# Layer 1 edges of a two-layer graph network: the inverse root moved from GpSimd's pow to Newton steps on VectorE, the normalisation to ScalarE

### What does this kernel compute?

```python
x = _layernorm(x + gnn0(x, node_vec1, edge_attr_4, edge_attr_8, src, dst))
x = _layernorm(x + gnn1(x, node_vec1, src, dst, edge_attr_4, edge_attr_64))

def _layernorm(x, axis=-1, eps=1e-05):
    m = jnp.mean(x, axis=axis, keepdims=True)
    v = jnp.var(x, axis=axis, keepdims=True)
    return (x - m) / jnp.sqrt(v + eps)
# gnn1, per edge (a = node_vec1)
h_s = s @ lin1_ws * a / sqrt(64);  h_v = einsum('nci,cd->ndi', v, lin1_wv) * a / sqrt(32)
hid = silu(edge_scalars @ fc_w1 / sqrt(64));  w = hid @ fc_w2 / sqrt(64)   # w1..w5
es, ev = h_s[edge_src], h_v[edge_src];  e0, e1 = edge_attr[:, :1], edge_attr[:, 1:4]
m_s1 = w1 * es * e0
m_s2 = w4 * einsum('eci,ei->ec', ev, e1) / sqrt(3)
m_v1 = (w2 * es)[:, :, None] * e1[:, None, :]
m_v2 = w3[:, :, None] * ev * e0[:, :, None]
m_v3 = w5[:, :, None] * cross(ev, e1[:, None, :]) / sqrt(2)
agg = segment_sum(concat(...), edge_dst) / 4      # then @ lin2, gate, residual
```

### What does the change do?

GpSimd no longer takes the pow. VectorE computes the inverse root of six variances (three pairs) at once, from an integer seed with three Newton steps, in three parts placed in three consecutive passes. It then forms a scale and an offset, and ScalarE applies them in four activations per pair. Because of that, y is kept in six buffers, and gathers and loads run three pairs further ahead. The edge vectors (components 0 to 3, then 1 and 2 again) are now written where the products read them by two transfers, in place of one transfer and three copies on VectorE. On TensorE the turn of x1 moves ahead of the network, and on ScalarE its copy too.

```diff
...
         keep("same", [P, PAIRS, 3, P], BF16)
         keep("src", [P, TILES], I32)
         keep("row", [P, TILES], I32)
-        keep("a_src", [P, TILES])
+        keep("a_src", [P, TILES + 2])
 
 
         keep("w0s", [P, 2 * S])
...
     idx = sb("g_idx", [P, 6, 2], I32)
     rows = sb("g_rows", [P, 6, 2], I32)
     a2 = sb("g_a2", [P, TILES])
-    half = sb("g_half", [P, 4])
-    e4 = sb("g_e4", [P, 2, 2, 4])
+    neg = sb("g_neg", [P, 6])
+    seed = sb("g_seed", [P, 6], I32)
+    sq = sb("g_sq", [P, 6])
+    t1 = sb("g_t1", [P, 6])
+    r1 = sb("g_r1", [P, 6])
+    r2 = sb("g_r2", [P, 6])
     e64 = sb("g_e64", [P, 2, 2, 64])
-    ye = sb("g_ye", [P, 2, 2, 6])
+    ye = sb("g_ye", [P, 6, 2, 6])
     al = sb("g_al", [P, 2])
-    y = sb("g_y", [P, 2, 2, FEAT])
+    y = sb("g_y", [P, 6, 2, FEAT])
     stats = sb("g_stats", [P, 2, 6])
-    mv = sb("g_mv", [P, 2, 2, 2])
-    var = sb("g_var", [P, 2, 2])
-    rstd = sb("g_rstd", [P, 2, 2])
-    ra = sb("g_ra", [P, 2])
+    mv = sb("g_mv", [P, 2, 6, 2])
+    var = sb("g_var", [P, 6])
+    rstd = sb("g_rstd", [P, 6])
+    ra = sb("g_ra", [P, 2, 3, 2])
+    off = sb("g_off", [P, 2, 3, 2])
     x1 = sb("g_x1", [P, 2, 2 * FEAT])
     xT = sb("g_xT", [P, 3 * P])
     eT = sb("g_eT", [P, P])
...
 
         def load_edges(q):
             if not first(q, 2):
-                sp.wait_ge(s["ye"], q.g - 1)
                 sp.wait_ge(s["eTp"], q.g - 1)
-            for name, to in (("edge_attr_4", e4), ("edge_attr_64", e64)):
+            for name, to, c0, n in (("edge_attr_4", ye[:, q.h6, :, 0:4], 0, 4), ("edge_attr_4", ye[:, q.h6, :, 4:6], 1, 2),
+                                    ("edge_attr_64", e64[:, q.h, :, :], 0, 64)):
                 if last(q):
                     e = 2 * (PAIRS - 1) * P
-                    sp.dma_start(to[:, q.h, 0, :], t[name][e:e + P, :]).then_inc(s[f"ein{q.h}"], 16)
-                    sp.dma_start(to[0:TAIL, q.h, 1, :], t[name][e + P:EDGES, :]).then_inc(s[f"ein{q.h}"], 16)
+                    sp.dma_start(to[:, 0, :], t[name][e:e + P, c0:c0 + n]).then_inc(s[f"ein{q.h}"], 16)
+                    sp.dma_start(to[0:TAIL, 1, :], t[name][e + P:EDGES, c0:c0 + n]).then_inc(s[f"ein{q.h}"], 16)
                 else:
-                    v = t[name][bass.ds(q.g * (2 * P), 2 * P), :].rearrange("(j p) c -> p j c", j=2)
-                    sp.dma_start(to[:, q.h, :, :], v).then_inc(s[f"ein{q.h}"], 16)
-
-        passes(sp, PAIRS, [(5, load), (3, load_edges)])
+                    v = t[name][bass.ds(q.g * (2 * P), 2 * P), c0:c0 + n].rearrange("(j p) c -> p j c", j=2)
+                    sp.dma_start(to, v).then_inc(s[f"ein{q.h}"], 16)
+
+        passes(sp, PAIRS, [(8, load), (3, load_edges)], 5)
 
     def gpsimd(pool):
-        pool.memset(half[:, :], -0.5).then_inc(s["half"], 1)
-        pool.wait_ge(s["half"], 1)
-
         def gather(j):
             def of(q):
 
...
                 pool.indirect_dma_start(agg[:, q.h, j, :], None, t["agg0"], at).then_inc(s[f"in{q.h}"], 16)
             return of
 
-        def root(q):
-
-            if q.h == 1:
-                pool.wait_ge(s["var"], q.g + 1)
-                if not first(q, 2):
-                    pool.wait_ge(s["ra"], q.g - 1)
-                pool.tensor_tensor(rstd[:, :, :], var[:, :, :], half[:, :].rearrange("p (g j) -> p g j", g=2),
-                                   ALU.pow).then_inc(s["rstd"], 1)
-
         def scatter(q):
 
             pool.wait_ge(s["rows"], q.g + 1)
...
                 pool.indirect_dma_start(t["agg1"], at, total[:, q.h, j, :], None,
                                         compute_op=ALU.add).then_inc(s[f"sc{q.h}"], 16)
 
-        passes(pool, PAIRS, [(-1, scatter), (5, gather(0)), (5, gather(1)), (4, root)])
+        passes(pool, PAIRS, [(-1, scatter), (8, gather(0)), (8, gather(1))])
 
     def tensor(pe):
         ident = k["ident"]
...
             ins.then_inc(s["xTp"], 1)
 
         def turn_edges(q):
-            pe.wait_ge(s[f"ein{q.h}"], (q.u + 1) * 32 + 32 * last(q))
+            pe.wait_ge(s[f"ein{q.h}"], (q.u + 1) * 48 + 48 * last(q))
             if not first(q, 1):
                 pe.wait_ge(s["h1"], q.g)
             plain(pe)
...
             pe.matmul(sump3[:, 0, :], eq[:, 1, :], msg[:, 1, :], start=False, stop=True)
             pe.matmul(sump3[:, 1, :], eq[:, 2, :], msg[:, 1, :], start=True, stop=True).then_inc(s["sump"], 1)
 
-        passes(pe, PAIRS, [(1, linear), (2, turn_edges), (-1, add_up), (0, turn_mid), (2, network1),
-                           (0, out), (2, turn), (2, network2)])
+        passes(pe, PAIRS, [(1, linear), (2, turn_edges), (-1, add_up), (0, turn_mid), (2, turn), (2, network1),
+                           (0, out), (2, network2)])
 
     def scalar(act):
         def turned(q):
...
                 act.wait_ge(s["sump"], q.g)
             act.copy(eq[:, :, :], k["same"][:, bass.ds(q.g, 1), :, :].rearrange("p g b e -> p (g b) e")).then_inc(s["eqs"], 1)
 
+        def norm(q):
+
+            act.wait_ge(s["off"], q.u3 + 1)
+            if not first(q, 2):
+                act.wait_ge(s["xTp"], q.g - 1)
+            for j in range(2):
+                for of, c0, n in ((0, S * j, S), (S, 2 * S + VC * j, VC)):
+                    ins = act.activation(x1[:, q.h, c0:c0 + n], y[:, q.h6, j, of:of + n], ACT.Identity,
+                                         bias=off[:, q.h6 // 3, q.h3, j:j + 1],
+                                         scale=ra[:, q.h6 // 3, q.h3, j:j + 1])
+            ins.then_inc(s["x1"], 1)
+
         def sources(q):
             if not first(q, 6):
                 act.wait_ge(s[f"in{q.h}"], (q.u - 2) * 32)
...
                 act.wait_ge(s[f"sc{q.h}"], (q.u - 2) * 32)
             act.copy(rows[:, q.h6, :], k["row"][:, bass.ds(q.g * 2, 2)]).then_inc(s["rows"], 1)
 
-        passes(act, PAIRS, [(6, sources), (1, targets), (1, weights), (2, edges_turned), (-1, summed), (0, mid_turned), (2, network),
-                            (0, scalars_out), (2, turned), (0, equal)], 5)
+        passes(act, PAIRS, [(9, sources), (1, targets), (1, weights), (2, edges_turned), (-1, summed), (0, mid_turned), (2, turned),
+                            (2, network), (3, norm), (0, scalars_out), (0, equal)], 5)
 
     def vector(dve):
-        dve.tensor_tensor(a2[:, :], k["a_src"][:, :], k["a_src"][:, :], ALU.mult).then_inc(s["a2"], 1)
+        dve.memset(k["a_src"][:, TILES:TILES + 2], 0.0)
+        dve.tensor_tensor(a2[:, :], k["a_src"][:, 0:TILES], k["a_src"][:, 0:TILES], ALU.mult).then_inc(s["a2"], 1)
         dve.wait_ge(s["a2"], 1)
 
         def layer0(q):
 
+            if not first(q, 6):
+                dve.wait_ge(s["x1"], q.g - 5)
             dve.wait_ge(s[f"in{q.h}"], (q.u + 1) * 32)
             dve.wait_ge(s[f"yin{q.h}"], (q.u + 1) * 16)
             dve.tensor_tensor(al[:, :], agg[:, q.h, :, FEAT], a2[:, bass.ds(q.g * 2, 2)], ALU.mult).then_inc(s["al"], 1)
             dve.wait_ge(s["al"], q.g + 1)
             for j in range(2):
-                ins = dve.scalar_tensor_tensor(y[:, q.h, j, :], agg[:, q.h, j, 0:FEAT], al[:, j:j + 1],
+                ins = dve.scalar_tensor_tensor(y[:, q.h6, j, :], agg[:, q.h, j, 0:FEAT], al[:, j:j + 1],
                                                yb[:, q.h, j, :], ALU.mult, ALU.add)
             ins.then_inc(s["y"], 1)
             dve.wait_ge(s["y"], q.g + 1)
             for j in range(2):
-                ins = dve.bn_stats(stats[:, j, :], y[:, q.h, j, :])
+                ins = dve.bn_stats(stats[:, j, :], y[:, q.h6, j, :])
             ins.then_inc(s["st"], 1)
             dve.wait_ge(s["st"], q.g + 1)
             plain(dve)
             for j in range(2):
-                ins = dve.bn_aggr(mv[:, q.h, j, :], stats[:, j, :])
+                ins = dve.bn_aggr(mv[:, q.h6 // 3, 2 * q.h3 + j, :], stats[:, j, :])
             ins.then_inc(s["mv"], 1)
-            dve.wait_ge(s["mv"], q.g + 1)
-            if not first(q, 2):
-                dve.wait_ge(s["rstd"], q.u)
-            dve.tensor_scalar(var[:, q.h, :], mv[:, q.h, :, 1], EPS, None, ALU.add).then_inc(s["var"], 1)
-
-        def norm(q):
-
-            dve.wait_ge(s["rstd"], q.u + 1)
-            dve.tensor_tensor(ra[:, :], rstd[:, q.h, :], k["a_src"][:, bass.ds(q.g * 2, 2)], ALU.mult).then_inc(s["ra"], 1)
-            dve.wait_ge(s["ra"], q.g + 1)
-            if not first(q, 2):
-                dve.wait_ge(s["xTp"], q.g - 1)
-            for j in range(2):
-                for of, c0, n in ((0, S * j, S), (S, 2 * S + VC * j, VC)):
-                    ins = dve.tensor_scalar(x1[:, q.h, c0:c0 + n], y[:, q.h, j, of:of + n], mv[:, q.h, j, 0:1],
-                                            ra[:, j:j + 1], ALU.subtract, ALU.mult)
-            ins.then_inc(s["x1"], 1)
-
-        def attributes(q):
-            dve.wait_ge(s[f"ein{q.h}"], (q.u + 1) * 32 + 32 * last(q))
-            dve.tensor_copy(ye[:, q.h, :, 0:3], e4[:, q.h, :, 1:4])
-            dve.tensor_copy(ye[:, q.h, :, 3:5], e4[:, q.h, :, 1:3])
```

(57 more changed lines are left out.)

### Where does the old version spend its time?

The page is one execution under the profiler, slowest core; times in us unless marked ns, Lnnn a source line. Parts: engine busy times, 40 slices in busy tenths (PEclk is TensorE's granted clock), DMA queues, the critical chain, the costliest instruction groups (busy, mean ns, idle before and its releaser), DMA issues.

```text
span 2872.9 us, 68676 instructions
## 1 busy us (share of the span) xinstructions
PE 2398.8 (83%) x14998; PEld 2020.5 (70%) x14998; DVE 2289.0 (80%) x9604; ACT 1777.2 (62%) x4904; POOL 2378.9 (83%) x2228
## 2 busy tenths in 40 slices
PE   2323887888885788888888789999999999999997
PEld 1113776777774576777777678888888888888886
DVE  7992455455553899999999779999999999999998
ACT  1211444444443344444444469999999999999998
POOL 6777787788885688888888689999999999999997
PEclk9999999999997899999999999999999999999999
DMA  5894887788886455555555456666666666666664
GB/s 204 351 328 93 192 201 185 189 199 203 199 199 147 79 85 84 84 83 84 85 84 84 84 183 227 224 230 226 224 224 228 227 224 225 227 226 225 225 226 169
DMA packets 401150, 521.97 MB, mean 182 GB/s; under 512 B 174666, under 2 KB 256848, under 8 KB 401104
## 3 DMA queue, kind: packets, MB, share of 16 engines
q1 hardware_dynamic: 292816, 452.80, 46.7%
q0 software_dynamic: 81536, 67.80, 17.6%
q10 hardware_dynamic: 26752, 0.86, 0.6%
HBM read 263.43 MB, written 257.40 MB: 181 GB/s over the span
## 4 chain that ended last, share of the span: by engine, by line
DVE 46%; issue 9%; PE 5%; POOL 3%; DMA 2%; DVEq 1%; ACT 1%; POOLq 0%; ACTq 0%
DVE n_stats L1460 13%; DVE n_y L1480 6%; DVE n_z L1500 6%; DVE n_mv L1465 4%; DVE pair L1491 4%; DVE pair L1488 2%; POOL d_agg L946 2%; DVE g_y L1108 2%; DVE g_x L1134 2%; DMA g_agg<-d_agg,g_idx 2%; DVE g_stats L1113 1%; PE pair L1026 1%; POOL g_agg L925 1%; DVE g_msg L1184 1%; DVE g_qy L1180 1%
## 5 line engine op out<-in xcount | busy, mean ns | idle before, releaser
L1372 PE MATMUL pair<-n1w,n_x1T 128*128 128x192 f32 (+2 forms) x2352 | 406.2, 322 | 0.0
L1432 ACT ACTIVATE n_x<-n_y,n_shift,n_rstd 128x160 f32<-128x160 f32 x784 | 344.2, 509 | 94.9 <-POOL n_shift L1320 94.7
L946 POOL DMA_INDIRECT d_agg<-g_total,g_rows x196 | 317.2, 1618 | 87.9 <-issue 70.4
L597 POOL DMA_INDIRECT d_agg<-total,rows x196 | 313.4, 1599 | 86.6 <-issue 50.3
L1372 PE MATMUL pair<-n0w,n_xT 128*128 128x160 f32 (+3 forms) x2352 | 365.8, 305 | 14.2 <-DVE n_y L1480 12.6
L1372 PEld LDWEIGHTS pair<-n1w,n_x1T 128*128 128x128 f32 x2352 | 348.8, 191 | 21.4
L1372 PEld LDWEIGHTS pair<-n0w,n_xT 128*128 128x128 f32 x2352 | 338.9, 191 | 25.1 <-issue 12.8
L1318 POOL TENSOR_TENSOR n_rstd<-n_var,n_half 128x8 f32<-128x8 f32 (+1 forms) x199 | 324.1, 1628 | 26.3 <-DVE n_var L1471 20.7
L1441 ACT ACTIVATE n_res<-n_z,n_shift,n_rstd 128x160 f32<-128x160 f32 x784 | 343.8, 511 | 2.7 <-POOL n_shift L1320 2.7
L1333 POOL TENSOR_TENSOR n_b<-n_b,n_x 128x640 f32<-128x640 f32 x196 | 304.0, 1551 | 15.4
L1397 PE MATMUL pair<-n_s,ident 128*128 128x384 f32 x784 | 285.4, 486 | 0.0
(11 more groups left out here) (195 smaller groups left out, 6559.4 us busy)
## 6 DMA issues: line engine op xcount, KB each, us to landing
d_agg<-zero SPq DMA_DIRECT2D x196, 384.0 KB
n_s<-d_agg SPq DMA_DIRECT2D x196, 384.0 KB, 4.1
d_agg<-zero SPq DMA_DIRECT2D x98, 644.0 KB
n_s<-d_agg SPq DMA_DIRECT2D x196, 322.0 KB, 3.5
n_x<-in_x SPq DMA_DIRECT2D x196, 320.0 KB, 3.0
out<-n_res SPq DMA_DIRECT2D x196, 320.0 KB, 2.2
d_ybase<-yb SPq DMA_DIRECT2D x98, 160.0 KB
g_yb<-d_ybase SPq DMA_DIRECT2D x98, 160.0 KB, 2.2
```

The costliest lines, as they stand in the source:

```text
L597: pool.indirect_dma_start(t["agg0"], at, total[:, q.h, j, :], None, compute_op=ALU.add).then_inc(s[f"sc{q.h}"], 16)
L946: pool.indirect_dma_start(t["agg1"], at, total[:, q.h, j, :], None, compute_op=ALU.add).then_inc(s[f"sc{q.h}"], 16)
L1372: return pe.matmul(o[:, d, c0:c0 + width], xTs[:, chunk * P:chunk * P + P], w[:, at:at + width], start=start, stop=stop, skip_group_check= ...
L1432: ins = act.activation(x1[:, q.h3, j, :], y[:, q.h, j, :], ACT.Identity, bias=shift[:, q.h, J + j:J + j + 1], scale=rstd[:, q.h, J + j:J + ...
```

### What were the times without the change?

| | |
|---|---|
| median of three runs | 2877.31 us (2870.36 to 2890.04) |
| profiled execution | 2874.62 us, span 2872.9 us |
| busy in the span | PE 83%, PEld 70%, DVE 80%, ACT 62%, POOL 83% |
| busy from 1300 to 1400 us, inside the changed stage | PE 85.84, PEld 70.26, DVE 91.95, ACT 48.35, POOL 81.96 us |
| granted TensorE clock there, DMA share | 1.00, 0.51 |

### What happened to the run time?

The edit saved 0.71% of the run time.

The changed kernel took 2857.72 us (median of 9 runs, 2847.8 to 2871.93) against 2877.31 us of the kernel before (9 runs): a ratio of 0.9929, with a 95% interval of 0.9904 to 0.9954. That is 19.6 us less by the medians, against 41 forecast. The profiled execution took 2854.56 us, its span 2852.6 us.

A forecast was written before the change was run, and what follows sets the result against it. The prediction took GpSimd to bind again, with little slack over VectorE: 0.48 us times 98 pairs saves 47 us, the deeper lead costs about 5, sum -42 us, so 2836 us, between 2818 and 2858.

The forecast's parts named there:

- GpSimd full before: Layer 1's edge stage: GpSimd has no idle time at 7.04 us per pair, scatters, gathers, pow and gaps included.
- VectorE only second: Layer 1's edge stage before the change: VectorE is the second limit behind GpSimd, 92% busy at 7.04 us per pair.
- VectorE's account: VectorE, layer 1's edge stage: loses 1.7 us per pair, regains 0.9 from Newton's root, then needs about 6.3 us.
- the prediction's slow case: Root operations take 0.4 us each, ScalarE's normalisation delays VectorE's pair end by 0.7 us: pair 7.2 us, kernel 2895 us.
- ScalarE and TensorE: ScalarE gains four activations, 1.5 us, staying below 5 of 6.5 us; TensorE's moved turn fills its 0.55 us midT wait.
- Filling and emptying: Ends of layer 1's edge stage: gathers 8 pairs ahead instead of 5 cost about 5 us.
- The new period: Layer 1's edge stage: GpSimd binds again and a pair takes layer 0's 6.56 us, 0.48 us less.

### Why was the prediction right about the side and wrong about the size?

**The main cause.** Before, two engines filled a pair of tiles at once, VectorE with its work and GpSimd with its work and the waits around its transfers, at about 7.07 us. Taking the pow from GpSimd alone, with VectorE's load kept, left a pair at 7.08 us and the kernel at 2882.95 us (ratio 0.9992): VectorE was busy 368.03 us in 400 and waited only 7.6 for another engine. Relieving VectorE alone (the changed kernel with the pow given back to GpSimd and no Newton steps) left it at 7.06 us and 2876.89 us (ratio 1.0003): a pair with the pow took 7.7 to 7.8 us on GpSimd, and the other two in three took 6.5 to 6.9. Both together gave 6.78 us and 2857.72 us (ratio 0.9929). The change is faster because it relieves both at once, and the gain stops near a third limit: a pair's first scatter waits for the landing of the scatters of the pair before. That third limit is read from the times in the traces; the wait itself was never taken out.

**GpSimd full before: right. VectorE only second: not so.** With the wait for the sum taken out of the kernel before, pairs with and without the pow took 7.5 and 6.5 us, GpSimd had no gap to spare, and the kernel did not move (2878.06 us). But VectorE was just as full, as the kernel without the pow shows. This was not foreseen; it made no difference to the sum, since the change relieved both.

**VectorE's account: right.** It was to lose 1.7 us per pair and get 0.9 back. By the windows its busy time went from 367.94 us in 400 at 7.07 us per pair, 6.5 us, to 333.16 at 6.78, 5.6 us: 0.9 less. A dependent operation of the root starts 0.19 to 0.20 us after the one before, and not the 0.4 us of the prediction's slow case:

```profile
1307.74 0.15 DVE L1135 TENSOR_TENSOR g_sq<-g_r 128x6 f32<-128x6 f32 x1
1307.93 0.17 DVE L1137 TENSOR_TENSOR g_t<-g_sq,g_neg 128x6 f32<-128x6 f32 x1
1308.13 0.17 DVE L1139 SCALAR_TENSOR_TENSOR g_r<-g_t,g_r 128x6 f32<-128x6 f32 x1
```

**ScalarE and TensorE: right.** The four activations of a pair were put at 1.5 us, and the timeline has 1.48. They stand ahead of ScalarE's copy of the message, but do not hold up VectorE's end of a pair, as the prediction's slow case had it: the copy ends at 1305.79, and VectorE comes to its part of the message at 1307.01, straight from its statistics and with no idle gap:

```profile
1304.02 1.48 ACT L1084 ACTIVATE g_x<-g_y,g_off,g_ra 128x64 f32<-128x64 f32 x4
...
1305.47 0.32 ACT L1064 COPY g_msg<-pair 128x192 f32<-128x192 f32 x1
...
1306.84 0.25 DVE L1126 BATCH_NORM_AGGREGATE g_mv<-g_stats 128x2 f32<-128x6 f32 x2 [0.16 <-DVE g_stats L1121]
1307.01 0.33 DVE L1209 TENSOR_TENSOR g_qy<-pair,g_ye 128x192 f32<-128x192 f32 x1
```

The earlier turn on TensorE was to fill its wait for midT, ScalarE's copy of the turned products; that wait fell from 31.1 to 14.0 us in 400.

**Filling and emptying: right.** Three pairs more of lead were put at 5 us. The two ends grew by 24.4 us, and three pairs fewer at 6.78 us lay between them, 20.3 us: 4 us.

**The new period: wrong, and this is the step that failed.** The prediction took 6.56 us per pair from layer 0's loop, "the same four transfers without a pow", on a GpSimd that is full again. It was 6.78 us. Over some 92 pairs the 0.22 us are 20 us, about all that is missing between the 42 us forecast and the 20 us measured (the profiled spans differ by 20.3 us). GpSimd was not full: its own work repeats in 6.50 us, as the pairs without a pow show when nothing holds them. Nor was layer 0's loop quite that of a full GpSimd. The row of its scatters in the kernel before, from 500 to 900 us, names two waits, for ScalarE's copy of the sum and for a landing:

```profile
L597 POOL DMA_INDIRECT d_agg<-total,rows x122 | 195.3, 1601 | 45.0 <-issue 31.2 <-ACT total L744 7.8 <-DMA d_agg<-total,rows 4.8
```

The same stretch of the same layer 0 code has 120 to 124 scatters in the eight traces, 6.45 to 6.67 us per pair, so the borrowed number was also not a firm one. After the change the same two kinds of wait stand above GpSimd's work.

The first is the chain of scatters. The program lets a pair's scatters start only when those of the pair before have landed: 1.93 to 2.0 us between the two scatters of a pair, 3.8 us on average from the second one's start to its landing, 0.8 to 0.9 us to the next start, about 6.65 us together. With the scatter moved one pair later and the sums in three buffers, so that nothing else holds it, a pair took 6.66 us. The program had that chain before the change too, hidden under the 7.07 us. By the times at which the scatters' semaphores rose for the last time, the second scatter landed 3.54 to 3.91 us after its start there, 3.73 on average, which makes about 6.56 us; after the change it was 3.81 on average. Why it became longer is not shown. The landing is not in the instruction's duration. The Trainium skill says so in "Perfetto Trace Analysis", in the summary of the profiler window per engine type: for a transfer issued by GpSimd the profile's end is that of the descriptor generation and leaves the movement of data out. The traces agree: the scatter's rows have 1.6 us, while two of them in one chain landed 3.81 and 3.97 us after their start. The Trainium skill's "DMA: Bandwidth & Descriptors" puts, in the anatomy of one transfer on GpSimd's path, a fixed 2.0 us per transfer mostly to the receipt from the memory; no run here separates that part.

The second is the wait for the sum, about 0.12 us per pair. In some pairs the loop through the sum closes over two pairs: scatters, gathers, landing, VectorE from al to the message, TensorE's sum, ScalarE's copy, and the next scatter. It shows in the chain of the changed kernel:

```profile
1318.94 0.17 DVE g_al L1113
1319.11 0.02 issue
1319.14 0.69 DVE g_y L1116 x2
...
1321.09 0.42 DVE g_msg L1213
1321.51 0.04 issue
1321.55 0.59 PE pair L1019 x2
1322.14 0.33 PE pair L1020 x2
1322.47 0.34 PE pair L1021 x2
1322.81 0.02 issue
1322.83 0.49 ACT g_total L1070
1323.32 0.04 issue
1323.36 0.04 POOLq L891
1323.40 0.79 issue
1324.19 0.31 POOL d_agg L939
```

The scatter starts 0.87 us after the copy of the sum ends, and 0.79 of it is "issue". The prediction counted such gaps, 0.4 to 0.7 us ahead of a pair's first scatter, into the time in which GpSimd is full. Moving the scatter one pair later opened this loop and brought the kernel to 2842.2 us, the pair to 6.66 us.

**What was ruled out.** VectorE's work as the main new limit: with one Newton step less, 0.2 us less per pair, the pair fell by 0.04 us (6.74). And the reordering on TensorE and ScalarE, the buffers and the edge transfers as a source of the gain by themselves: all of them stood in the kernel with the pow given back, which won nothing.

**What stays open.** Taking the wait between the scatters of two pairs away was not tried, since neighbouring pairs may add to the same row. Layer 0's loop has a like chain: by its semaphores in the trace of the kernel before, 1.93 us between the scatters, 3.69 to the landing and 0.92 to the next start, 6.54 us together. Its rows are 161 columns long and not 192; whether that is why it lands sooner was not tried.

### What carries over to other kernels?

When two engines are equally full, test relief of each alone before you credit the change to one: here either alone gave nothing. Before you take an engine's busy time plus gaps as the next floor, write down the serial chains that pass through it with the landing times of its transfers, since a wait hidden under the removed work can become the floor. When you borrow a period from another loop, look first at what ended its idle time: here its row named the waits. A repeated gap that was longer than its neighbours' (0.4 to 1.0 us against 0.30) was a wait here, though it was labelled "issue".

### What did the runs show of the hardware?

- A GpSimd indirect transfer that follows another starts 0.30 us after it ends, but 0.8 us after the last semaphore instruction ahead of it when it has waited (1315.65 to 1316.45, 1323.40 to 1324.19). That is why a wait that ends while the previous gather still runs shows up as a gap of only 0.4 to 0.5 us.
- In the changed kernel with the late scatter, the landings in the chain came 3.66 to 4.35 us after the second scatter's start (1300 to 1550 us, median 3.81), and 3.42 to 3.58 us in seven of the emptying, where no gathers followed; an eighth took 7.94 us there, and why is not shown. Gathers alone do not explain it, as in the kernel before with the late scatter, with gathers behind each pair, the scatters landed in 3.4 to 3.7 us (1100 to 1500 us, median 3.6).
- The pow on six columns took 1.36 to 1.38 us, against 1.05 on four and 1.65 on eight (node stage): an estimated 0.15 us a column and 0.45 us for the rest.
